# Part loads issued from ScalarE's queue, the first two x tiles turned by DMA, and a different split of the first sums

**Trace summary.** How to read it: one execution, slowest core, us unless ns; L and a number is a source line. 1 busy time by engine, 2 the same in 40 slices (tenths; PEclk the granted TensorE clock), 3 DMA queues, 4 the chain that set the end, 5 groups by cost and what they waited for, 6 DMA issues and landing times.

```text
span 466.2 us, 7054 instructions
## 1 busy us (share of the span) xinstructions
PE 455.6 (98%) x2292; PEld 222.4 (48%) x2306; DVE 392.0 (84%) x729; ACT 294.6 (63%) x415; POOL 127.5 (27%) x199
## 2 busy tenths in 40 slices
PE   7999999999999999999999999999999999999996
PEld 6777774344444444544444444444444444444442
DVE  2478798868968989999998978999998888888784
ACT  4666997675676788886887456545555555555441
POOL 0000000003222222223242412435444444443510
PEclk9999999999999999999999999999999999999999
DMA  8999300137799999979999963453444433335434
GB/s 262 335 390 409 117 1 1 40 141 270 197 262 238 240 344 236 265 160 217 243 218 238 219 144 59 61 71 80 89 105 92 89 85 82 82 82 83 105 70 113
DMA packets 133054, 76.16 MB, mean 163 GB/s; under 512 B 108832, under 2 KB 115488, under 8 KB 132512
## 3 DMA queue, kind: packets, MB, share of 16 engines
q1 hardware_dynamic: 132336, 75.52, 64.9%
q10 hardware_dynamic: 688, 0.26, 0.2%
HBM read 45.61 MB, written 4.19 MB: 107 GB/s over the span
## 4 chain that ended last, share of the span: by engine, by line
PE 76%; DVE 9%; ACT 5%; DMA 4%; SPq 3%; issue 2%; POOL 1%; DVEq 0%; ACTq 0%; POOLq 0%
PE B L1054 18%; PE B L990 17%; PE B L960 15%; PE B L1079 8%; PE B L933 6%; ACT GA L577 3%; DMA RA<-GA 2%; SPq L356 2%; DVE VA L1409 2%; DVE hm L1415 2%; PE B L842 2%; PE B L1046 2%; ACT RA L585 2%; PE B L889 2%; PE B L832 1%
## 5 line engine op out<-in xcount | busy, mean ns | idle before, releaser
L1054 PE MATMUL B<-GA,RA 128*128 128x512 bf16 x512 | 116.2, 380 | 0.0
L990 PE MATMUL B<-VA,RA 128*128 128x512 f16 x384 | 85.5, 379 | 1.4 <-DMA RA<-GA 1.3
L960 PE MATMUL B<-GA,RA 128*128 128x512 f16 x384 | 86.1, 379 | 0.3 <-DVE RA L1327 0.3
L1054 PEld LDWEIGHTS B<-GA,RA 128*128 128x128 bf16 x512 | 47.5, 98 | 59.9 <-issue 7.0
L766 ACT ACTIVATE GA<-B,unscale 128x512 f32<-128x512 f32 x64 | 42.9, 686 | 28.7 <-PE B L1054 27.5
L960 PEld LDWEIGHTS B<-GA,RA 128*128 128x128 f16 x384 | 37.3, 98 | 46.4 <-issue 2.7
L990 PEld LDWEIGHTS B<-VA,RA 128*128 128x128 f16 x384 | 37.1, 98 | 46.9 <-issue 4.1
L469 POOL TENSOR_TENSOR RA<-RA,rsum 128x1024 f32<-128x1024 f32 x16 | 34.9, 2179 | 86.6 <-DVE rsum L1345 86.6
L1079 PE MATMUL B<-VA 128*128 128x512 bf16 x242 | 56.8, 379 | 1.2 <-DMA VA<-VA 0.5
L1409 DVE SCALAR_TENSOR_TENSOR VA<-B,unscale,GA 128x512 f32<-128x512 f32 x64 | 46.8, 747 | 12.1 <-PE B L1054 9.5
L1079 PEld LDWEIGHTS B<-VA 128*128 128x128 bf16 x256 | 25.0, 98 | 30.9 <-issue 0.9
(11 more groups left out here) (138 smaller groups left out, 671.3 us busy)
## 6 DMA issues: line engine op xcount, KB each, us to landing
RA<-L_ffn_out_w SPq DMA_DIRECT2D x16, 512.0 KB, 4.6
RA<-L_ffn_val_w SPq DMA_DIRECT2D x16, 512.0 KB, 4.7
RA<-L_ffn_gate_w SPq DMA_DIRECT2D x12, 512.0 KB, 4.3
VA<-L_xattn_Wq SPq DMA_DIRECT2D x4, 1024.0 KB, 11.4
XA<-L_xattn_Wo SPq DMA_DIRECT2D x4, 1024.0 KB, 13.7
XA<-x SPq DMA_DIRECT2D x4, 1024.0 KB, 7.7
out<-XA SPq DMA_DIRECT2D x16, 256.0 KB, 2.2
VA<-L_ffn_gate_w SPq DMA_DIRECT2D x4, 512.0 KB, 16.1
```

What stands on the lines that cost most here:

```text
L960: mm = pe.matmul(B01[:, half, :], xnT[:, s, xp, m, :], GA[:, gp, m, b, 512 * half:512 * half + 512], start=(n == 0), stop=(n == 3 * DM - 1))
L990: mm = pe.matmul(B45[s][:, :], probT[:, s, pp, j, :], VA[:, b, vp, j, :], start=(j == 0 and n == 0), stop=(j == NJ - 1 and n == 2))
L1054: mm = pe.matmul(bank, xqT[:, s, m, :], w[:, c // 2, 2 * (c % 2):2 * (c % 2) + 2, :, m, :], start=(first and m == 0), stop=(not first and ...
```

**Old kernel.**

| what | value |
|---|---|
| time, median of 3 (lowest to highest) | 469.25 us (468.29 to 471.0) |
| the profiled execution | 468.1 us, its span 466.2 us |
| TensorE busy (granted clock) | 455.6 us, 98% (full throughout) |
| VectorE, ScalarE, GpSimd busy | 392.0, 294.6, 127.5 us |
| longest shares of the chain that ended last | TensorE 76%, VectorE 9%, ScalarE 5%, DMA 4%, SyncE's queue 3% |
| of it, ScalarE writing GA (L577) and taking magnitudes of Wo (L585) | 3% and 2% |
| 40 to 60 us: TensorE, ScalarE busy | 19.01 and 18.65 of 20 us |
| 80 to 90 us: TensorE, VectorE, ScalarE busy | 10.00, 9.27 and 6.90 of 10 us |
| 180 to 220 us: TensorE, VectorE, ScalarE busy | 40.00, 37.51 and 33.82 of 40 us |
| 260 to 466 us: TensorE busy | 201.20 of 206 us |

**Computes.**

```python
# attention, 16 heads, x is (4, 512, 512), ctx is (4, 64, 128)
q_big  = einsum('bshk,hkq->bshq', (LN(x) @ Wq.T).reshape(b, s, 16, 128), w_kc_q)
q_r    = einsum('bshq,hqr->bhsr', q_big, W_qr)
k_r    = einsum('bld,hdr->bhlr', kv_rope, W_kr)
attn   = softmax(einsum('bhsr,bhlr->bhsl', q_r, k_r))
ctx_c  = einsum('bhsl,bld->bhsd', attn, kv_rope)
x      = x + tanh(g_xattn) * (einsum('bhsd,hkd->bshk', ctx_c, w_kc_kv).reshape(b, s, 2048) @ Wo.T)

# feed-forward: each weight (2048 x 512) becomes -1, 0 or 1 times its mean magnitude
def bit_linear(x, w, b):
    x_dq = round(x * 127 / rowmax(|x|)) / (127 / rowmax(|x|))
    gamma = mean(|w|)
    return x_dq @ (clip(round(w / gamma), -1, 1) * gamma).T + b
x = x + tanh(g_ffn) * bit_linear(silu(bit_linear(LN(x), gate_w, gate_b)) * bit_linear(LN(x), val_w, val_b), out_w, out_b)
```

**Patch.** Four things are altered. The loads of the pieces to be summed after the first two are issued by ScalarE on its own DMA queue, both right behind the two sums of the tile, and SyncE issues only the first two. x of tiles 0 and 1 is split in two 16-bit parts in SBUF and turned by a DMA, as tiles 3 and later are; tile 2 stays with TensorE. Of the first four pieces, which VectorE summed alone in eight halves, ScalarE now takes two whole. The first turns of Wo on TensorE come after heads 2 and 4 in place of 1 and 3, with their copies after them.

```diff
--- before.py
+++ after.py
@@ -110,6 +110,7 @@
         ternary = raf[:, 8704:9728].bitcast(BF16).rearrange("p (s n) -> p s n", s=2)
         xn = raf[:, 10752:11264]
         x_parts = raf[:, 8192:8704].bitcast(F16).rearrange("p (k n) -> p k n", k=2)
+        early_parts = raf[:, 9216:9728].bitcast(F16).rearrange("p (k n) -> p k n", k=2)
         x_first = [raf[:, 9216:9728], raf[:, 10240:10752]]
         xnT = raf[:, 9728:10752].bitcast(F16).rearrange("p (s t m n) -> p s t m n", s=2, t=2, m=DM)
 
@@ -155,7 +156,7 @@
         smax = sb("smax", [P, 2, H], F32)
         ssum = sb("ssum", [P, 2, H], F32)
         rsum = sb("rsum", [P, 2, H], F32)
-        wsum = sb("wsum", [P, NM, NU + NG], F32)
+        wsum = sb("wsum", [P, NM, NU + NG // 2], F32)
         gam = sb("gam", [P, 4, NM], F32)
         am = sb("am", [P, 2, 4], F32)
         unscale = sb("unscale", [P, 2, 2], F32)
@@ -263,7 +264,7 @@
 
         def sum_columns(m):
 
-            return NU + NG if m == GATE else NU
+            return NU + NG // 2 if m == GATE else NU
 
         def v_bank(j, f):
 
@@ -328,12 +329,10 @@
                     dst = ga16[:, q, 2 * s + i, m, :].rearrange("p (c n) -> p c n", n=P)
                 sp.dma_start_transpose(out=dst, in_=ternary[:, i, :]).then_inc(l_t[i], 16)
 
-            def load_sums(t):
+            def first_sums():
 
                 for i in range(2):
-                    if t:
-                        sp.wait_ge(u_sum, 2 * t + i - 1)
-                    m, n = sum_source(t)
+                    m, n = sum_source(0)
                     load_unit(unit_s, m, i, n % 2, n // 2, l_us)
 
             def turn_terns(t, i):
@@ -343,9 +342,10 @@
             def turn_x(t):
 
                 sp.wait_ge(a_xTl, t + 1)
-                sp.wait_ge(a_sc, 2 * t - 2)
+                if t > 2:
+                    sp.wait_ge(a_sc, 2 * t - 2)
                 sp.dma_start_transpose(out=xnT[:, t % 2].rearrange("p t m n -> p (t m) n"),
-                                       in_=x_parts.rearrange("p k n -> p (k n)")).then_inc(l_xn, 16)
+                                       in_=(x_parts if t > 2 else early_parts).rearrange("p k n -> p (k n)")).then_inc(l_xn, 16)
 
             def turn_parts(t):
 
@@ -362,8 +362,10 @@
                 sp.wait_ge(f_r, 6 * t + 6)
                 sp.dma_start_transpose(out=xqT[:, s, :, :], in_=xqr[:, s, :]).then_inc(l_xT[s], 16)
 
+            turn_x(0)
             sp.wait_ge(v_done, NJ)
-            load_sums(0)
+            first_sums()
+            turn_x(1)
             sp.wait_ge(woT_done, H)
             sp.wait_ge(s_wo, H // 2)
             load_x(0)
@@ -386,8 +388,6 @@
                             turn_xq(0, 0)
                 if t in (1, 2):
                     turn_parts(t - 1)
-                if t + 1 < NS:
-                    load_sums(t + 1)
                 if t == 0:
                     load_x(1)
                     load_x(2)
@@ -584,8 +584,8 @@
                         act.wait_ge(s_wo, k)
                     act.activation(absolute, wo_sb[:, k // 2, 1024 * (k % 2):1024 * (k % 2) + 1024], ACT.Abs,
                                    accum_out=mx_wo[:, k:k + 1]).then_inc(s_wo, 1)
-                if n in (7, 9):
-                    wo_copy(n // 2 - 3)
+                if n in (9, 11):
+                    wo_copy(n // 2 - 4)
             act.wait_ge(l_g, 32)
             act.activation(tg[:, :], tg[:, :], ACT.Tanh).then_inc(s_tg, 1)
 
@@ -593,18 +593,24 @@
 
             def x_high(t, s):
 
-                act.wait_ge(a_xT, t + 1)
-                if old(t, 2):
-                    act.wait_ge(a_sc, 2 * t - 2)
+                act.wait_ge(a_xT, 1)
+                act.wait_ge(a_sc, 2 * t - 2)
                 act.activation(xnT[:, s, 0].rearrange("p m n -> p (m n)"), B6[:, :], ACT.Copy).then_inc(a_xTh, 1)
 
             def v_high_part(j, f):
 
                 act.wait_ge(v_done, 2 * j + f + 1)
                 if j == NG and f == 1:
-                    act.wait_ge(s_gs, 2 * NG)
+                    act.wait_ge(s_gs, 3 * NG // 2)
                 act.activation(VA[:, 2 * f:2 * f + 2, 0, j, :], v_bank(j, f)[:, :, :], ACT.Copy,
                                scale=scl[:, 1:2]).then_inc(v_high, 1)
+
+            def x_part(t):
+
+                act.wait_ge(a_xn, t + 1)
+                if t == 1 or t > 3:
+                    act.wait_ge(l_xn, 16 * (t if t == 1 else t - 1))
+                act.activation((x_parts if t > 2 else early_parts)[:, 0, :], xn, ACT.Copy).then_inc(a_xTh, 1)
 
             wo_copy(2)
             wo_copy(3)
@@ -614,8 +620,12 @@
                     wo_copy(2 * j + 4)
                     wo_copy(2 * j + 5)
                 v_high_part(j, 1)
+                if j in (0, 2):
+                    u = j // 2
+                    act.wait_ge(l_gs[u], 16)
+                    act.activation(first_units[u], first_units[u], ACT.Abs, accum_out=wsum[:, GATE, u:u + 1]).then_inc(s_gs, 1)
                 if j in (1, 3):
-                    x_high(j // 2, j // 2)
+                    x_part(j // 2)
 
             def prob_high(t, s):
 
@@ -639,6 +649,16 @@
                 act.wait_ge(l_us[i], 16 * (t + 1))
                 act.activation(unit_s[:, i, :], unit_s[:, i, :], ACT.Abs, accum_out=wsum[:, m, k:k + 1]).then_inc(u_sum, 1)
 
+            def next_unit(t, i):
+
+                m, n = sum_source(t + 1)
+                act.wait_ge(u_sum, 2 * t + i + 1)
+                if m == OUT:
+                    act.dma_start(unit_s[:, i, :], ow_u[2 * (n // 2) + n % 2, i]).then_inc(l_us[i], 16)
+                else:
+                    act.dma_start(unit_s[:, i, :].rearrange("p (a d) -> p a d", a=2),
+                                  (gw_u, vw_u)[m][2 * n + i]).then_inc(l_us[i], 16)
+
             def tern(t, i):
 
                 n, m = 2 * (t - TB) + i, MATS[t // TB - 1]
@@ -657,13 +677,6 @@
                 act.wait_ge(a_xTl, t)
                 act.activation(xn, XA[:, t, :], ACT.Identity, bias=nm[:, s, :], scale=rs[:, s, :]).then_inc(a_xn, 1)
 
-            def x_part(t):
-
-                act.wait_ge(a_xn, t + 1)
-                if t > 3:
-                    act.wait_ge(l_xn, 16 * (t - 3))
-                act.activation(x_parts[:, 0, :], xn, ACT.Copy).then_inc(a_xTh, 1)
-
             def x_integers(t, s, i):
 
                 act.wait_ge(f_q, t + 1)
@@ -683,6 +696,9 @@
 
                 for i in range(2):
                     unit_sum(t, i)
+                if t + 1 < NS:
+                    for i in range(2):
+                        next_unit(t, i)
 
             def attend(t, s):
 
@@ -711,6 +727,8 @@
                     v_high_part(NJ - 2, 1)
                 if t == 1:
                     unit_sum(1, 1)
+                    for i in range(2):
+                        next_unit(1, i)
                 if t < NT - 2 and t != 1:
                     normal(t + 2, s)
                     if t:
@@ -902,9 +920,9 @@
                         mm = pe.matmul((B01, B23)[h % 2][:, mm_, m * BL:(m + 1) * BL], wq_sb[:, h, d0:d0 + P],
                                        T_sb[:, h, :], start=True, stop=True)
                     mm.then_inc(g_done, 1)
-                if h in (1, 3):
+                if h in (2, 4):
                     for e in range(2):
-                        turn_wo(e, (range(DM - 1), (DM - 1,))[h // 2])
+                        turn_wo(e, (range(DM - 1), (DM - 1,))[h // 4])
 
             turn_wo(2)
             turn_wo(3)
@@ -940,16 +958,14 @@
                     turn_wo(2 * j + 4)
                     turn_wo(2 * j + 5)
                 values(j, 1)
-                if j in (1, 3):
-                    turn_x(j // 2)
 
             def scores(t, s, b, half):
 
                 if half == 0:
-                    if t < 3:
+                    if t == 2:
                         pe.wait_ge(a_xTl, t + 1)
                     else:
-                        pe.wait_ge(l_xn, 16 * (t - 2))
+                        pe.wait_ge(l_xn, 16 * (t + 1 if t < 2 else t))
                     if old(t, 1):
                         pe.wait_ge(a_sub, t)
                     else:
@@ -997,7 +1013,7 @@
                 if b:
                     pe.wait_ge(u_gam, b)
                 else:
-                    pe.wait_ge(s_gs, 2 * NG)
+                    pe.wait_ge(s_gs, 3 * NG // 2)
                 n = sum_columns(MATS[b])
                 pe.matmul(B7[:, 0:n], ones[:, :], wsum[:, MATS[b], 0:n], start=True, stop=True).then_inc(u_gsum, 1)
 
@@ -1220,7 +1236,7 @@
 
                 dve.wait_ge(a_rs, t + 1)
                 if old(t, 1):
-                    dve.wait_ge(a_xT, t)
+                    dve.wait_ge(a_xTl, t)
                 dve.tensor_scalar(xn, tile_x(t), mv[:, s, 0:1], rs[:, s, :], ALU.subtract, ALU.mult).then_inc(a_xn, 1)
 
             def x_low(t, s):
@@ -1231,7 +1247,8 @@
             def x_part_low(t):
 
                 dve.wait_ge(a_xTh, t + 1)
```

(13 more changed lines are left out.)

**Predicted.** TensorE was taken to bound the kernel almost everywhere the change acts, so only work leaving its stream or vanished waits count. 469.25 - 1.18 gave about 468.0 us; predicted 467.9 us, range 465.8 to 470.6 us.

**After the run.** Change in run time: +1.1%.

The changed kernel takes 475.41 us (median of 4 runs, 474.83 to 475.9), the kernel before 469.52 us beside it. The ratio is 1.0112, with a 95% interval of 1.0075 to 1.0149: slower by about 5.9 us. The profiled execution took 475.5 us, its span is 473.5 us.

The account below looks back on a forecast made before the run.

Parts of the forecast that it names:

- Turning x of tiles 0 and 1 by DMA saves TensorE 1.18 us.: From 80 to 92 us TensorE's transposes of x leave its stream: 0.59 us per pair, together 1.18 us.
- Moving the turns of Wo gains nothing.: TensorE's 0.6 us wait for Wo goes, counted as nothing: from 41 to 64 us the chain runs through busy ScalarE.
- ScalarE has 6.2 us to spare in 40, about 1.5 us per tile, so one issue of 0.9 us fits.: In the 40 us from 180, ScalarE's spare time was to hold the loads' issue, about 0.9 us per tile.
- The loads were not what made TensorE wait.: TensorE's 1.3 us of waits for turned probabilities come after 220 us, where no load for the sums is left.
- The strongest way to the other side, 471.6 us: Issues delay the exponential, VectorE waits; half of each of eight reaches TensorE, 8 x 0.45 us; chance of over 0.5% slower 0.13.
- The sum.: Whole kernel: 469.25 us less 1.18 us for turning x gives about 468.0 us; 467.9 us was predicted.

**Why the prediction was wrong.**

The prediction was 467.9 us, with 465.8 to 470.6 us as its range; the changed kernel takes 475.4 us, beside 469.5 us before.

**The main cause of the slowdown is that ScalarE issues the loads of the pieces to be summed.** With these loads given back to SyncE and everything else of the change kept, the kernel took 468.3 us; with their issue by ScalarE as the only change to the kernel before, 476.1 us. It costs in two ways, each shown on its own, and of the 7.3 us between the two profiled spans they make 3.03 and 2.67:

1. *The place of the issue, from tile 4 on.* The second issue waits for the second sum, then takes 0.37 us, and delays the split of the probabilities by 0.60 us in every tile. Split, subtraction, clip and rounding form a loop between ScalarE and VectorE, which went from 11.47 to 12.08 us per tile, where TensorE needs 11.23. Four tiles took 48.27 us in place of 45.24. With nearly all bytes of the loads left out the loop stayed at 12.08 us and the kernel took 471.2 us; with the same nearly empty loads issued at a later place it fell to 11.46 us and the time to 467.5 us.
2. *The bytes of the early loads, beside SyncE's transposes.* Before, SyncE's order put these loads behind the transpose of tile 0's probabilities (121.22 us, behind 119.95). ScalarE issues the first one ahead of it (119.21 us, the transpose follows at 120.33). The transposes of the low parts of tiles 0 and 1 took 5.6 and 9.1 us to land, 3.0 and 6.2 us before, and TensorE waited 1.41 and 0.92 us for them. With only the six loads summed in tiles 2 to 4 cut to 64 of 1024 columns, and still issued by ScalarE at the same places, the two landed in 3.0 and 3.1 us, these waits vanished and the kernel took 471.6 us.

The steps of the prediction:

- *Turning x of tiles 0 and 1 by DMA saves TensorE 1.18 us.* Right in kind, too large. Both DMAs landed in time, but the stage fell from 31.22 to 30.58 us, by 0.64. The prediction had said that TensorE doesn't wait for VectorE there. That held only while the transposes of x stood in between. VectorE starts the low part of VA in question 8.27 us after the stage's first product, as before (8.28), and TensorE, 0.59 us sooner, waits 0.17 us for it at 81.55 us and in stretched groups of products (3.90 and 3.94 us in place of 3.65). This is read from the traces; no run took VectorE's work out.
- *Moving the turns of Wo gains nothing.* Right for the two profiled executions: the wait for Wo, 0.6 us, went, and the wait for GA's low parts grew from 0.6 to 1.5 us. From GA's first product to VA's first the stage took 32.43 us before and 32.53 after. But where Wo lands later, the old place costs: in the profiled execution of the kernel with only the loads' issue moved, TensorE waited 3.3 us for Wo and this stage took 36.83 us. With the turns moved it took 32.5 to 32.8 us in all eight traces.
- *ScalarE has 6.2 us to spare in 40, about 1.5 us per tile, so one issue of 0.9 us fits.* This is the step that failed. It read slack from an idle share; the loop went from 11.47 to 12.08 us per tile. ScalarE's idle time (1.65 us per tile) was a wait for VectorE's clip inside the loop, and that clip comes later when ScalarE's split comes later. Idle time inside a loop of two engines is no room for work that stands between them.
- *The loads were not what made TensorE wait.* True of the kernel before, but the prediction then took for granted that their traffic is neutral. It never asked what an earlier issue collides with, though SyncE had issued loads and transposes in one fixed order. The first stretch of the loop grew by 2.67 us.
- *The strongest way to the other side, 471.6 us: the issues stand ahead of the split of the probabilities and the exponential.* Nearly the right mechanism, with a chance that was too small. VectorE waited for the split, not the exponential; 0.6 us per tile got through, not 0.45; and the collision was not in it.
- *The sum.* 469.25 - 1.18 is 468.07 us; the forecast stood 0.2 us below it without a term for that.

**What to carry to other kernels.**

Slack of an engine is read from the period of the loop that it is in, against the period of the bounding engine (here 11.47 against 11.23 us, so none), and not from its idle share. A DMA issue that waits for the engine's own last result costs the wait too; behind it, the next work stands. And a fixed order on one queue can be worth something: before loads move to a second queue, look at which transfer that an engine is about to wait for they will overtake (here a load at 119.21 us overtook a transpose at 120.33, which then took 5.6 us to land in place of 3.0).

**What the runs showed of the hardware.**

- An issue on ScalarE's queue ran while ScalarE's sum ran: 0.38 us at 174.30, inside the sum of 174.17 to 175.21. Only the issue whose wait needed that sum cost anything.
- Transposes of the probabilities, 3.0 us to land at the least, took up to 8.0 us in the kernel before, 9.1 us in the changed kernel, and 10.8 us in a kernel in which ScalarE issued the loads from tile 4 on some 5 us later, between the roundings of the tile's two pieces. The ten loads of gate and value pieces to be summed took 7.2 us in the median on the second queue, beside 5.4 us from SyncE before. With six loads nearly emptied, the transposes of the probabilities landed in 3.4 us in the median (4.8 before, 4.7 in the changed kernel).
- Landing times move between traces without any edit. The kernel with the later issue has the same instructions as the changed kernel up to about 144 us, yet tile 1's transpose took 6.20 us in one and 9.09 in the other. So the size of the collision, 2.67 us here, is that of one execution; that it is the loads' bytes is shown by the medians too (475.4 and 471.6 us).
- Taking one cost away did not give its share back. With the issue moved later the four tiles fell from 48.27 to 45.07 us, and yet the kernel took 476.8 us: TensorE waited 3.55 us for tile 2's transposed probabilities, and a sum waited 1.11 us for its load. With the early loads also given back to SyncE the kernel took 475.3 us, and a sum waited 2.76 us. Why the transposes of tile 2's probabilities took 5.67 us in one kernel and 10.76 in the other is open, and so is how much of the last 1.22 us, after the four tiles, belongs to the change: that stretch was 264.9 to 269.2 us in the eight kernels of the experiments. Its waits for turned probabilities were 1.3 us before, 2.5 us in the changed kernel and 1.4 us with all loads back on SyncE. Nor does any run say whether VectorE's order could give back the 0.54 us lost of the 1.18.
